# A recommendation model on one core: tables gathered two by two for 64 samples in every chunk, half of the Gram step in mid second layer, weight splits in quarters, contiguous block turns

**Profile.** The page is one execution under the profiler, slowest core; times in us unless marked ns, Lnnn a source line. Parts: engine busy times, 40 slices in busy tenths (PEclk is TensorE's granted clock), DMA queues, the critical chain, the costliest instruction groups (busy, mean ns, idle before and its releaser), DMA issues.

```text
span 194.8 us, 4217 instructions
## 1 busy us (share of the span) xinstructions
PE 167.2 (86%) x1772; PEld 129.1 (66%) x1772; DVE 86.8 (45%) x128; ACT 52.0 (27%) x79; POOL 107.5 (55%) x111
## 2 busy tenths in 40 slices
PE   6699969495498457688999999799999989999983
PEld 6436436384486235476788887678888868888982
DVE  2614278058898911207326331723632641531422
ACT  0052566252145710121203322211343030211114
POOL 3778777788887877777777777777720000000000
PEclk9856999969879965599999999999999999999999
DMA  2999999539979423444344543333520000000000
GB/s 49 268 236 226 319 346 358 173 93 256 389 224 251 131 45 53 54 55 62 48 54 89 119 54 54 52 53 53 155 37 0 0 0 0 0 3 0 0 0 0
DMA packets 9878, 21.23 MB, mean 109 GB/s; under 512 B 2943, under 2 KB 4486, under 8 KB 9868
## 3 DMA queue, kind: packets, MB, share of 16 engines
q0 software_dynamic: 3488, 7.30, 22.4%
q1 hardware_dynamic: 6146, 13.31, 20.8%
q10 hardware_dynamic: 234, 0.48, 1.1%
HBM read 19.51 MB, written 1.57 MB: 108 GB/s over the span
## 4 chain that ended last, share of the span: by engine, by line
PE 50%; POOL 27%; issue 9%; DVE 8%; DMA 4%; ACT 2%; DVEq 0%; POOLq 0%
POOL gathered L284 26%; PE sum_ps L726 16%; PE gram_ps L726 11%; PE gram_ps L711 5%; PE turn_ps L754 5%; DVE gram_by_sample L519 4%; PE feat_ps L698 4%; DMA gathered<-in_L_rec_emb_tables,rows 4%; PE sum_ps L737 2%; PE sum_ps L736 2%; PE sum_ps L741 2%; PE feat_ps L833 1%; DVE sums L530 1%; DVE gram L511 1%; PE gram_ps L718 1%
## 5 line engine op out<-in xcount | busy, mean ns | idle before, releaser
L284 POOL DMA_INDIRECT gathered<-in_L_rec_emb_tables,rows x104 | 105.6, 1016 | 31.9 <-issue 31.1
L726 PE MATMUL sum_ps<-w_hi,h_hi 128*128 128x512 f32 (+1 forms) x72 | 30.6, 425 | 0.0
L726 PE MATMUL sum_ps<-w_hi,h_lo 128*128 128x512 f32 (+1 forms) x72 | 28.4, 394 | 0.0
L726 PE MATMUL sum_ps<-w_lo,h_hi 128*128 128x512 f32 (+1 forms) x72 | 28.3, 393 | 0.0
L416 ACT ACTIVATE h_hi<-turn_ps 128x512 fp32r<-128x512 f32 (+1 forms) x21 | 12.1, 578 | 56.0 <-PE turn_ps L754 56.0
L698 PE MATMUL feat_ps<-ident,gathered 128*128 128x128 f32 x104 | 16.9, 298 | 8.5 <-DMA gathered<-in_L_rec_emb_tables,rows 4.6
L490 DVE TENSOR_TENSOR w_lo<-w_raw,w_hi 128x1024 fp32r<-128x1024 f32 (+1 forms) x17 | 20.1, 1217 | 5.5 <-ACT w_hi L373 5.5
L698 PEld LDWEIGHTS feat_ps<-ident,gathered 128*128 128x128 f32 x104 | 13.2, 152 | 13.5 <-DMA gathered<-in_L_rec_emb_tables,rows 5.4
L536 DVE SCALAR_TENSOR_TENSOR h_lo<-turn_ps,h_hi 128x512 fp32r<-128x512 f32 (+1 forms) x21 | 13.9, 664 | 12.2 <-ACT h_hi L416 12.2
L373 ACT ACTIVATE w_hi<-w_raw 128x1024 fp32r<-128x1024 f32 (+1 forms) x17 | 17.0, 1049 | 6.3 <-DMA w_raw<-in_L_rec_tw 6.3
L711 PE MATMUL gram_ps<-feat 128*27 128x27 f32 x1024 | 13.0, 196 | 5.2 <-issue 2.8
(11 more groups left out here) (92 smaller groups left out, 201.4 us busy)
## 6 DMA issues: line engine op xcount, KB each, us to landing
w_raw<-in_L_rec_tw SPq DMA_DIRECT2D x4, 1024.0 KB, 7.2
w_raw<-in_L_rec_tw SPq DMA_DIRECT2D x6, 512.0 KB, 5.6
gathered<-in_L_rec_emb_tables,rows POOLq DMA_INDIRECT x104, 3.5
xpart<-xpart_dram SPq DMA_DIRECT2D x3, 512.0 KB, 3.4
b<-in_L_rec_tb SPq DMA_DIRECT2D x2, 512.0 KB, 10.9
xpart_dram<-share_stage SPq DMA_DIRECT2D x2, 512.0 KB, 9.6
bw1s<-in_L_rec_bw SPq DMA_DIRECT2D x1, 512.0 KB
xpart_dram<-sums SPq DMA_DIRECT2D x1, 512.0 KB, 2.8
```

What stands on the lines that cost most here:

```text
L284: pool.indirect_dma_start(out=gat[:, k, :], out_offset=None, in_=all_rows, in_offset=bass.IndirectOffsetOnAxis(ap=rows[:, col:col + 1], ax ...
L726: m = pe.matmul(dst, h[part == 2][:, k, :], w[part == 1][:, k, cols], start=step == 0, stop=step == 3 * count - 1)
```

**Old kernel.**

| what | value |
|---|---|
| median of 3 runs (lowest, highest) | 196.91 us (195.76, 197.54) |
| the profiled execution: time, span | 196.63 us, 194.8 us |
| busy share of the span: PE, POOL, DVE, ACT | 86%, 55%, 45%, 27% |
| passes of the loop, by the start of the second layer on TensorE | 61.00, 106.38, 139.35 us |
| the same of chunk 3, behind the loop | 170.74 us |
| mean of an indirect gather on POOL | 1016 ns, x104 |
| mean of a w_lo split of 128x1024 on DVE | 1217 ns, x14 |

**Task.**

```python
x = dense
for w, b in bot_params:
    x = relu(x @ w + b)
feats = vmap(lambda tbl, idx: tbl[idx])(emb_tables, indices)
T = concatenate([x[None], feats], axis=0).transpose(1, 0, 2)   # 512 x 27 x 128
Z = einsum('bie,bje->bij', T, T)
R = Z[:, TRIU_I, TRIU_J]                                       # 351 pairs
x = concatenate([x, R], axis=1)
for i, (w, b) in enumerate(top_params):
    y = x @ w + b
    x = sigmoid(y) if i == n_top - 1 else relu(y)
```

**Patch.**

- The grouping that chunk 0 had is used for all chunks: a gather fetches two tables for 64 samples, and the first four groups hold the even samples' rows, the last four the odd samples'. The row numbers of the later chunks are therefore turned by 12 small matmuls instead of three transposes.
- `gram(nxt, 0)` needs only the first four groups, and now stands in the middle of the second half of the second layer; the last groups' features and `gram(nxt, 1)` stand at the end of the second layer, and `turn_pairs` in the third layer, four matmuls before its end.
- Each `w_lo` split on VectorE is made by four operations of a quarter of the columns.
- VectorE's block turn writes contiguous blocks (`both` is laid out [WRAP, ZB]), and ScalarE's pick of the pairs reads with stride.
- In the head, shares 2 and 3 stand ahead of `gram(0, 0)`, some splits and copies change places, and 26 instead of 12 transposes keep TensorE busy before `turn_pairs(0)`.

```diff
-GROUPS = (4, 3, 4, 3, 4, 3, 3, 2)
-HEAD = (4, 3, 4, 2, 4, 4, 3, 2)
-FEATURES_BEHIND = (2, 3, 4, 6)
+GROUPS = (4, 3, 4, 2, 4, 4, 3, 2)
 DMA = 16
+PARTS = 4
...
-        both, _ = new("gram_by_sample", [P, ZB, WRAP])
+        both, _ = new("gram_by_sample", [P, WRAP, ZB])
...
-                first, sizes = (HEAD_FIRST, HEAD) if c == 0 else (FIRST, GROUPS)
-                for g, size in enumerate(sizes):
-                    if c == 1:
-
-                        pool.wait_ge(turned, sum(at < FIRST[g] + size for at in HEAD_FIRST))
-                    elif c > 1:
+                for g, size in enumerate(GROUPS):
+                    if c > 0:
 
                         pool.wait_ge(turned, NG * (c - 1) + g + 1)
-                    for k in range(first[g], first[g] + size):
+                    for k in range(FIRST[g], FIRST[g] + size):
...
+            def features(c, g):
+
+                n, h = 2 * GROUPS[g], g // (NG // 2)
+                f = 1 + 2 * (FIRST[g] - h * n_tab // 2)
+                act.wait_ge(turned, NG * c + g + 1)
                 act.activation(feat[:, h:P:2, f:f + n],
                                feat_ps[0][:, 0:n * SUB].rearrange("p (f b) -> p b f", f=n),
-                               ACT.Copy).then_inc(feat_even, 1)
...
-                skewed = both[:, :, :].rearrange("p j i -> p (j i)")[:, 0:NF * (WRAP + 1)].rearrange(
-                    "p (j i) -> p j i", i=WRAP + 1)
-                act.activation(prs[:, :, :], skewed[:, :, 1:ND + 1], ACT.Copy).then_inc(pairs_read, 1)
+                blocks = both[:, 1:2, 0:1]
+                skewed = bass.AP(blocks.tensor, blocks.offset, [list(blocks.ap[0]), [ZB + 1, NF], [ZB, ND]])
+                act.activation(prs[:, :, :], skewed, ACT.Copy).then_inc(pairs_read, 1)
...
-            head_features(0)
+            features(0, 0)
             act.wait_ge(x_raw, 1)
             act.activation(feat[:, :, 0], xT[:, 0:P], ACT.Copy).then_inc(feat_x, 1)
-            head_features(2)
+            features(0, 2)
             cut(W2 + 1)
             cut(W2 + 2)
+            cut(W2 + 3)
             gram_out(0)
-            cut(W2 + 3)
-            head_features(4)
+            features(0, 4)
+            features(0, 6)
             cut(W2 + 4)
             cut(W2 + 5)
-            head_features(6)
             cut(W2 + 6)
+            cut(W2 + 7)
             pairs(0)
-            cut(W2 + 7)
             cut(W3)
...
             with act.Fori(0, CHUNKS - 1) as c:
                 bottom_feature(c + 1)
-                for g in range(0, NG, 2):
-                    features(c + 1, g)
+                features(c + 1, 0)
+                features(c + 1, 2)
+                relu_hi(h2h[:, 0:4, :], 0, 2 * c + 2)
+                features(c + 1, 4)
                 gram_out(c + 1)
-                second_out(c, c + 1)
+                features(c + 1, 6)
+                relu_hi(h2h[:, 4:8, :], 1, 3 * c + 2)
+                pairs(c + 1)
...
-                dve.tensor_tensor(piece[i][1], piece[i][2], piece[i][0].bitcast(F32), ALU.subtract).then_inc(w_lo, 1)
+                hi, lo, raw = piece[i][0:3]
+                n = hi.shape[-1] // PARTS
+                for part in range(PARTS):
+                    cols = slice(part * n, (part + 1) * n)
+                    dve.tensor_tensor(lo[:, cols], raw[:, cols], hi[:, cols].bitcast(F32), ALU.subtract).then_inc(w_lo, 1)
+
+            def features(c, g):
+
+                n, h = 2 * GROUPS[g], g // (NG // 2)
+                f = 1 + 2 * (FIRST[g] - h * n_tab // 2)
+                dve.wait_ge(turned, NG * c + g + 1)
                 dve.tensor_copy(feat[:, h:P:2, f:f + n],
                                 feat_ps[1][:, 0:n * SUB].rearrange("p (f b) -> p b f", f=n)).then_inc(feat_odd, 1)
...
-                    dve.transpose(both[:, :, first_column:first_column + count].rearrange("p j i -> p i j"),
+                    dve.transpose(both[:, first_column:first_column + count, :],
                                   zs[:, 0:count, :]).then_inc(blocks_turned, 1)
...
             share(0, xpart)
-            head_features(3)
+            features(0, 3)
             share(1, sums)
             share(2, stage2)
+            share(3, stage3)
             cut(W2)
-            head_features(5)
-            share(3, stage3)
+            features(0, 5)
             cut(W2 + 1)
-            head_features(7)
+            features(0, 7)
             cut(W2 + 2)
             gram_out(0)
             turn_blocks(0)
...
             with dve.Fori(0, CHUNKS - 1) as c:
-                for g in range(1, NG, 2):
-                    features(c + 1, g)
+                features(c + 1, 1)
+                features(c + 1, 3)
                 dve.wait_ge(b1_in, DMA)
                 add_bias(0, 2 * c + 2, b1[:, 0:BANK])
+                relu_lo(h2l[:, 0:4, :], h2h[:, 0:4, :], 0, 2 * c + 2)
+                features(c + 1, 5)
+                add_bias(1, 2 * c + 2, b1[:, BANK:2 * BANK])
+                features(c + 1, 7)
+                relu_lo(h2l[:, 4:8, :], h2h[:, 4:8, :], 1, 3 * c + 2)
                 gram_out(c + 1)
                 turn_blocks(c + 1)
-                second_out(c, c + 1)
+                pairs(c + 1)
                 third_sums(c)
...
-                behind = 1 + h if isinstance(c, int) else 2
-                pe.wait_ge(feat_even, NG // 2 * c + NG // 4 * behind)
-                pe.wait_ge(feat_odd, NG // 2 * c + NG // 4 * behind)
+                pe.wait_ge(feat_even, NG // 2 * c + NG // 4 * (1 + h))
+                pe.wait_ge(feat_odd, NG // 2 * c + NG // 4 * (1 + h))
...
+            def third_layer(first, end):
+                return layer(gram_ps[0][:, :], (h2h, h2l), (w3h, w3l), slice(0, n3), range(first, end), K2)
+
+            def second_and_third(c):
+
+                nxt = c + 1
+
+                def rows(half, first, end):
+                    for k in range(first, end):
+                        if half == 0:
+                            if k == 4:
+                                pe.wait_ge(turn_lo[1], 1 + 3 * c + 1)
+                            pe.wait_ge(w_lo, PARTS * (W2 + k + 1))
+                        second_layer(half, k, k + 1)
 
                 pe.wait_ge(turn_lo[0], 1 + 2 * c + 1)
-                for k in range(K1):
-                    if k == 4:
-                        pe.wait_ge(turn_lo[1], 1 + 3 * c + 1)
-                    pe.wait_ge(w_lo, W2 + k + 1)
-                    second_layer(0, k, k + 1)
-                    if nxt is not None and k in FEATURES_BEHIND:
-                        pair = FEATURES_BEHIND.index(k)
-                        features(nxt, 2 * pair)
-                        features(nxt, 2 * pair + 1)
-                if nxt is not None:
-                    gram(nxt, 0)
-                    pe.wait_ge(sum_read[0], CHUNKS + 2 * c + 2)
-                    turn(0, sums[:, 0:BANK], 2 * c + 1)
-                    second_layer(1, 0, 2)
-                    gram(nxt, 1)
-                    second_layer(1, 2, 7)
-                    turn_pairs(nxt)
-                    second_layer(1, 7, 8)
-                else:
-                    second_layer(1, 0, 4)
-                    pe.wait_ge(sum_read[0], CHUNKS + 2 * c + 2)
-                    turn(0, sums[:, 0:BANK], 2 * c + 1)
-                    second_layer(1, 4, 8)
-                pe.wait_ge(w_lo, W3 + 4)
-
-                pe.wait_ge(gram_act, c + 1 if nxt is None else c + 2)
-                pe.wait_ge(turn_lo[0], 1 + 2 * c + 2)
-
-                def third_layer(first, end):
-                    if nxt is not None:
-                        return layer(gram_ps[0][:, :], (h2h, h2l), (w3h, w3l), slice(0, n3), range(first, end), K2)
-                    for j in range(2):
-                        third_half(j, first, end)
-
-                third_layer(0, 4)
+                rows(0, 0, 3)
+                features(nxt, 0)
+                features(nxt, 1)
+                rows(0, 3, 5)
+                features(nxt, 2)
+                rows(0, 5, 7)
+                features(nxt, 3)
+                rows(0, 7, 8)
+                rows(1, 0, 2)
+                pe.wait_ge(sum_read[0], CHUNKS + 2 * c + 2)
+                turn(0, sums[:, 0:BANK], 2 * c + 1)
+                rows(1, 2, 4)
+                features(nxt, 4)
+                gram(nxt, 0)
+                rows(1, 4, 6)
+                features(nxt, 5)
+                rows(1, 6, 8)
+                features(nxt, 6)
                 pe.wait_ge(sum_read[1], CHUNKS + 2 * c + 2)
                 turn(1, sums[:, BANK:2 * BANK], 3 * c + 1)
-                third_layer(4, 3 * K2 // 2)
+                features(nxt, 7)
+                gram(nxt, 1)
+
+                pe.wait_ge(w_lo, PARTS * (W3 + 4))
+                pe.wait_ge(gram_act, c + 2)
+                pe.wait_ge(turn_lo[0], 1 + 2 * c + 2)
+                third_layer(0, 3 * K2 // 2)
                 pe.wait_ge(turn_lo[1], 1 + 3 * c + 2)
-                if nxt is not None:
```

(125 more changed lines are left out.)

**After the run.** New time over old: 0.932, so faster.

The kernel after takes 183.26 us (median of 4 runs, 182.96 to 183.49) where the kernel before took 196.49 us beside it (median of 4): a ratio of 0.932, 95% interval 0.927 to 0.937. The forecast was 188.4 us with a range of 184.5 to 193.0: the direction was right, the gain was put too low, 8.5 us for 13.2. The profiled execution took 183.46 us with a span of 181.7 us.

A forecast was written before the change was run, and what follows sets the result against it. TensorE was taken to bound the kernel from the loop's first pass on, standing still there for features; 4.6 (gathers) + 3 (clock) - 1 (splits) + 2 (head), about 8.5 us, gave 188.4 us, 8 chances in 10 between 184.5 and 193.0.

The forecast's parts named there:

- six pieces behind the Gram step: First pass: all six remaining second-layer pieces stand behind the Gram step and cannot fill TensorE's 7.8 us of waits.
- The waits for gathers: First pass: with nearly the whole second layer ahead of the last features, both TensorE waits for gathers go, 4.6 us.
- safeguard: First pass: quartered splits bring chunk 1's last gather forward about 4 us, which only makes the 4.6 us gain safe.
- The clock: First pass: most of the stretch near half clock, 73 to 83 us, goes with the gather waits, about 3 us.
- The waits for the copies behind splits: First pass: TensorE's waits for the ScalarE and VectorE copies behind weight splits stay, about 3 us.
- The head: Before the first pass: the copy ahead of the odd Gram half no longer waits behind a share and split, about 2 us gained.
- The term for the splits: End of the head: five quartered splits take an estimated 7 us, not 5.76; the pass starts about 1 us later.
- The block turns: Later passes: third-layer matmuls cover the copy, block turns of 2.69 us and pick; faster turns bring nothing there.
- The later passes: After the first pass: the pairs' wait, about 1 us, goes, but a copy and an add become exposed, about 1 us; no change.
- The rival that short splits do most of it: First pass: gathers run faster beside short splits, the order only follows; splits alone give at least 4%; no chance stated.

**Why the prediction was right in direction and too small.**

**The main cause.** The gain of 13.2 us is for the most part TensorE no longer standing still, and no longer running at the lower clock, in the first pass of the loop: 45.38 us became 35.40. The largest single piece of this is the new order of TensorE's work. Before, all eight pieces of the second half of the second layer stood behind the last features of the next chunk; now all eight stand ahead of them. (The forecast spoke of six pieces behind the Gram step; behind the last features stood nine, one of the first half and these eight.) With the old order of the loop alone put back, the pass took 41.42 us and the kernel 188.43 (0.965 of before, where the whole change gives 0.932). Short splits are the second part: taken away from the kernel after, they made the pass 2.3 us longer and the kernel 185.32 us (0.951 of before); added alone to the kernel before, they made the pass 2.0 us shorter and the kernel 1.1% faster (0.989, interval 0.980 to 0.999), in a trace whose pass holds an unexplained pause of 2.85 us. The parts depend on each other, so these numbers are not shares of a sum: between the pass with the splits alone (43.34 us) and the pass with everything but the loop's order (41.42 us) lie 1.9 us that were not taken apart.

**The waits for gathers, forecast to go (4.6 us): right, but not by the order alone.** TensorE waited 3.09 and 1.55 us for gathers before and not at all after. The forecast took the short splits for a safeguard. With whole splits in the kernel after, the last gather of chunk 1 started at 73.98 instead of 70.40 us, and TensorE waited for gathers again, 1.09, 0.93 and 1.33 us; with short splits and the loop's old order it waited 2.00 us. It is the two together that end these waits in a kernel with the shorter head.

**The clock, forecast at 3 us: the number came true, partly by luck.** The same matmuls of the pass were busy for 36.24 us at a mean granted clock of 0.85 and for 33.28 at 0.95. Before, the granted clock was 0.50 from 69.2 to 82.0 us, behind the waits of 1.49 and 1.67 us; matmuls of 128x512 started every 0.43 us there (the 1.2 GHz level) and every 0.23 us later (2.4 GHz). TensorE was busy for 8.15 us in that stretch, so about half of it, an estimated 4.1 us, was the clock's. After, the stretch is gone, but the first eight matmuls of the pass start every 0.43 us, behind waits of 0.76 and 1.28 us, and take 3.49 us instead of 1.95. The forecast had put the old stretch too small and the new one at nothing. The new one goes with the quartered splits, which delay the adds ahead of the pass: in the one trace with whole splits the pass ran at 1.00 from its start.

**The waits for the copies behind splits, forecast to stay at about 3 us: this step failed.** They were 1.49 us (ScalarE) and 1.67 us (VectorE) before; after, only 0.88 us for VectorE is left. The third group of features now follows five pieces of the second layer instead of four, and the fourth follows seven instead of four, so TensorE reaches them when the copies are nearly done. For VectorE's copy the order is shown to be the cause: with the old order put back it cost 2.68 us again. ScalarE's wait stayed away with the old order, and was 0.85 us with the new order and whole splits, where the pass starts at full clock; so the slow start of the pass, which gives the copy time, is the likelier cause there; no run shows it alone. This is the 2.3 us by which the first pass was forecast too small: 7.6 against 10.0.

**The head, forecast at 2 us less for the order and 1 us more for the splits: this step failed too.** The head became 3.6 us shorter, not 1. Its odd Gram half starts 3.5 us earlier, at 43.05 instead of 46.55. But with the head's old order put back it started at 43.72, and the pass 0.9 us later than after: the order is worth 0.7 to 0.9 us, not 2 (the kernel took 184.72 us). The larger cause is a pause of 2.35 us that TensorE made inside the even Gram half before, for which the profile names no releaser, with a stretch at a clock of 0.54 behind it: with the old order and without the pause the way from the even to the odd half took 9.43 us instead of 13.39. The change ended the pause without aiming at it. The forecast counted the delay of the copy behind that pause and never asked what had delayed TensorE; what ends it is open. Against it stand 1.1 us by which the first features come later, most of them for the smaller matmuls that turn the row numbers (1.61 us instead of 0.55); the forecast had no term for them. The term for the splits was right in size: from the turn of the pairs to the first pass, with whole splits in the kernel after, the head took 8.09 us instead of 8.92. The kernel before took 8.56, but had a stretch at low clock in it. The whole head was 1.6 us shorter with whole splits; of that, 0.55 us stand inside the odd Gram half (1.26 instead of 1.81 us), for which no cause is known.

**The block turns, forecast to bring nothing in the loop and given no term in the head: right in the loop, missing in the head.** In the loop the third layer's matmuls cover them. In the head copy, turns, pick and the pairs' turn stand one behind another with nothing but warming transposes beside them, and there the turns' 1.1 us less, minus 0.3 us more for the pick, count. With the old layout that stretch took 5.99 us instead of 5.43. The whole kernel's 184.57 us is not clear enough of the 183.26 and 183.72 us of the kernel after to show it in the time.

**The later passes, forecast at no change: nearly right.** They went from 32.97 and 31.39 to 32.75 and 32.02 us. The wait for the pairs is gone, 1.01 us in the second pass but only 0.45 in the third, and 0.46 us for an add and 0.61 us for a copy are now exposed in each.

**The rival that short splits do most of it: it missed in all three runs.** It needed at least 4% from the splits alone, and they gave 1.1%; it allowed 186 us with the loop's old order, which took 188.43; and it wanted at least 188 us with whole splits, which took 185.32. The pause of 2.85 us in the first of these traces hides part of what the splits give, but it does not touch the other two. That gathers are slowed by splits is true all the same: up to 1.97 us beside the last five splits when they were whole, mostly 1.03 to 1.20 when they were quartered, 0.94 where no split ran beside them. A split has two inputs in SBUF. The Trainium skill's page "GPSIMD Engine Reference", section "Specifications", says that GpSimd shares its SBUF interfaces with VectorE and meets contention from instructions with two SBUF inputs; by that rule, the trace agrees, as gathers beside the block turns, with one input, kept to 0.94 us.

**What to carry to other kernels.**

When an engine waits for a late input, count how much independent work stands behind that input in its program; moving it in front was worth more here (6.0 us of the pass) than making the input come earlier (2.0 to 2.3 us), though neither alone ended the waits for gathers once the head was short. Before sizing a reorder, follow a late copy back to the engine that fed it, a pause included: here most of what the forecast credited to the order belonged to a pause. A new wait ahead of a stage can cost clock in it as well: here the first eight matmuls of the pass took 3.49 us instead of 1.95. And ask for each chain separately whether it is covered: the same block turn is free in the loop and counts in the head.

**What the hardware showed that was not expected.**

- VectorE's block turn of 27 blocks of 32 by 32 took 1881 ns with a stride of 160 bytes between neighbouring outputs and 1078 ns with contiguous ones. ScalarE's pick of 351 values went the other way, 507 ns from adjacent values and 847 ns with a stride of 128 bytes. The Trainium skill's page "SBUF — State Buffer", section "Door 1: The DMA port swizzle", states that each SBUF access that crosses to a new line of 16 bytes pays a penalty; both numbers agree with it.
- TensorE can pause for 1.45 to 2.85 us in the middle of a run of 128 small Gram matmuls with no releaser in the profile (seen three times, in two kernels). In the head it did so behind the 124th of 128 in the kernel before and in the one with quartered splits, and not at all in the kernel after. Its cause is open: no run here isolates it.
- One VectorE operation of 1217 ns cut into four of 0.35 us each costs 1.0 us in five (5.76 to 6.79 us), and shortens a GpSimd gather beside it from up to 1.97 to mostly 1.04 us.
